# Local attention: the bias of 18 late score tiles is added by VectorE from a true-order copy

**Profile.** How to read it: one execution, slowest core, us unless ns; L and a number is a source line. 1 busy time by engine, 2 the same in 40 slices (tenths; PEclk the granted TensorE clock), 3 DMA queues, 4 the chain that set the end, 5 groups by cost and what they waited for, 6 DMA issues and landing times.

```text
span 356.2 us, 5257 instructions; the slowest of 8 cores (350.3 to 356.2 us)
## 1 busy us (share of the span) xinstructions
PE 302.3 (85%) x1928; PEld 243.7 (68%) x1928; DVE 196.8 (55%) x665; ACT 156.6 (44%) x248; POOL 104.7 (29%) x99
## 2 busy tenths in 40 slices
PE   0899999987499699796976989998979889979991
PEld 0489877787377577574864868886858667767781
DVE  1720102479877648838753768777731107562865
ACT  2344344600265568361301745524426465663760
POOL 2458300222316104540625102423147000610331
PEclk9999999999889699898555999999999999976996
DMA  7799600000000000014113113813730000000001
GB/s 200 224 213 275 128 3 3 0 2 0 2 0 0 1 2 0 0 26 90 34 20 69 21 18 76 149 31 61 159 100 0 2 2 0 0 0 2 0 29 31
DMA packets 40178, 17.58 MB, mean 49 GB/s; under 512 B 28788, under 2 KB 37080, under 8 KB 40152
## 3 DMA queue, kind: packets, MB, share of 16 engines
q1 hardware_dynamic: 35656, 10.08, 13.9%
q0 software_dynamic: 4208, 6.51, 8.1%
q10 hardware_dynamic: 288, 0.65, 0.6%
HBM read 12.09 MB, written 0.55 MB: 35 GB/s over the span
## 4 chain that ended last, share of the span: by engine, by line
PE 54%; DVE 21%; POOL 10%; issue 6%; ACT 4%; DMA 2%; POOLq 0%; ACTq 0%; DVEq 0%
PE ps L1094 6%; PE ps L437 4%; PE ps L91 4%; PE ps L1120 4%; PE ps L92 3%; PE ps L93 3%; DVE z L353 3%; PE ps L1101 3%; POOL rstd L278 3%; DVE ps L1223 3%; POOL hid_lo L793 3%; PE ps L1069 3%; DVE stats L259 2%; PE ps L698 2%; PE ps L697 2%
## 5 line engine op out<-in xcount | busy, mean ns | idle before, releaser
L1173 ACT ACTIVATE prob<-ps 128x512 f32<-128x512 f32 (+2 forms) x64 | 35.6, 559 | 42.5 <-PE ps L1101 41.0
L697 PE MATMUL ps<-hid_hi,h 128*128 128x512 f32 x128 | 53.0, 414 | 1.1 <-POOL hid_lo L793 1.0
L278 POOL TENSOR_TENSOR rstd<-rstd,minus_half 128x4 f32<-128x4 f32 x18 | 18.6, 1036 | 116.6 <-DVE rstd L265 116.6
L698 PE MATMUL ps<-hid_lo,h 128*128 128x512 f32 x128 | 52.2, 408 | 0.0
L1223 DVE CUSTOM_DVE_ANT_0 ps<-ps,bias_q 128x224 f32<-128x224 f32 (+6 forms) x128 | 43.6, 397 | 11.7 <-PE ps L1069 11.4
L1069 PE MATMUL ps<-kcat,q_apart 128*128 128x224 f32 (+6 forms) x128 | 28.2, 319 | 5.1 <-DMA q_apart<-qcat 2.8
L759 ACT ACTIVATE hid_hi<-ps,ff_scale 128x512 fp32r<-128x512 f32 x32 | 22.3, 696 | 21.4 <-PE ps L698 21.2
L793 POOL TENSOR_TENSOR hid_lo<-gelu,hid_hi 128x512 fp32r<-128x512 f32 x16 | 20.6, 1314 | 37.4 <-ACT gelu L763 37.4
L697 PEld LDWEIGHTS ps<-hid_hi,h 128*128 128x128 f32 x128 | 25.2, 197 | 9.3 <-POOL hid_lo L793 2.8
L1101 PEld LDWEIGHTS ps<-qcat,k_apart 128*128 128x128 f32 x152 | 26.5, 190 | 5.1
L385 PE MATMUL ps<-ident,xn 128*128 128x128 f32 x32 | 9.0, 375 | 24.2 <-DVE xn L284 19.6
(11 more groups left out here) (161 smaller groups left out, 689.1 us busy)
## 6 DMA issues: line engine op xcount, KB each, us to landing
h<-in_L_h1t POOLq DMA_DIRECT2D x2, 1024.0 KB, 13.1
h<-in_L_h2t POOLq DMA_DIRECT2D x2, 1024.0 KB, 14.1
q_apart<-qcat SPq DMA_DIRECT2D x32, 64.0 KB, 2.2
k_apart<-kcat SPq DMA_DIRECT2D x16, 88.0 KB, 2.8
bias_k_lo_raw<-bias_by_distance SPq DMA_DIRECT2D x2, 512.0 KB, 12.2
k_apart<-kcat SPq DMA_DIRECT2D x16, 64.0 KB, 2.1
wk_raw<-in_L_WK ACTq DMA_DIRECT2D x1, 512.0 KB, 3.7
x<-in_x SPq DMA_DIRECT2D x2, 256.0 KB, 6.0
```

Of the source, the lines that this page charges most:

```text
L278: nc.gpsimd.tensor_tensor(rstd[:, cols], rstd[:, cols], minus_half[:, :], ALU.pow).then_inc(rstd_ready, 1)
L697: pe.matmul(ps[:, bank, :], w[:, k, o * P:(o + 1) * P], hid_hi[i][src][:, k, :], start=(k == 0), stop=False)
L698: return pe.matmul(ps[:, bank, :], w[:, k, o * P:(o + 1) * P], hid_lo[i][src][:, k, :], start=False, stop=(k == NB - 1))
L1173: nc.scalar.activation(prob[:, k % SLOTS, cols], ps[:, ring_bank(step), cols], ACT.Exp).then_inc(prob_ready, 1)
```

**Starting point.**

| | us |
|---|---|
| median of 3 runs | 358.31 (356.24 to 359.07) |
| the profiled execution's own time | 358.04 |
| its span, slowest core (core 2) | 356.2 (cores 350.3 to 356.2) |
| PE busy in the span | 302.3 (85%) |
| DVE busy | 196.8 (55%) |
| ACT busy | 156.6 (44%) |
| POOL busy | 104.7 (29%) |
| the 18 tiles of the change, from the first's scores to the last weighing (core 2) | about 256.4 to 290.3 |

**Computes.**

```python
scores = jnp.einsum('bhnd,bhnod->bhno', q, K_all) * scale
scores = scores + pos_bias.T[None, :, None, :]
scores = jnp.where(valid[None, None], scores, -jnp.inf)
alpha = jax.nn.softmax(scores, axis=-1)
out = jnp.einsum('bhno,bhnod->bhnd', alpha, V_all)
```

**Modification.** Eighteen score tiles, pairs p = 0, 1, 2 of round 2 with u = 2 and 3 and of all of round 3, get no bias matmuls. VectorE reads their scores in PSUM, adds the bias in float32 and writes the sum to `prob` in SBUF, and ScalarE takes the exponential in place there. The bank is then free after VectorE's addition. The bias comes from a second copy of the table in HBM, reversed, so that reading it along the diagonals gives the rows in true order; four DMAs load three pairs each for either half of the heads into parts of `bias_k_hi` and `bias_k_lo` that nobody reads any more, once the tiles of rounds 0 and 1 are done. The reversed row is made by a VectorE copy in the first layer. The step "project_out" of the first half moves from 2.6 to 2.7, and its four tail steps from 2.7 to 2.78 and on.

```diff
-            act.wait_ge(table_out, 16)
+            act.wait_ge(table_out, 2 * 16)
...
+            dve.wait_ge(bias_row_ready, 1)
+            nc.vector.tensor_copy(bias_back, backwards(bias_row)).then_inc(bias_back_ready, 1)
...
+            at(2.07, "late_bias")
             at(2.5, "flat_turn", 0)
-            at(2.6, "project_out", 0)
+            at(2.7, "project_out", 0)
             for k in range(TAIL):
-                at(2.7 + 0.15 * k, "tail", WA, 0, k)
+                at(2.78 + 0.15 * k, "tail", WA, 0, k)
...
+        BIASED = [s for s in order if s[0] == "prob" and s[3] < 3 and (s[1] == 3 or s[1] == 2 and s[2] >= U // 2)]
+        BIASED_AT = {s: k for k, s in enumerate(BIASED)}
+
+        def late_bias(pair):
+
+            half = (bias_k_hi, bias_k_lo)[pair // 4]
+            flat_at = f32(half[:, 4 + pair % 4, :])
+            back = backwards(flat_at)
+            return bass.AP(back.tensor, back.offset, [list(back.ap[0]), [0, 2], list(back.ap[-1])])
+
...
+            if before in BIASED_AT:
+                pe.wait_ge(biased, BIASED_AT[before] + 1)
+            elif before[0] == "prob":
                 pe.wait_ge(prob_ready, PROB_AT[before] + 1)
...
+            elif what == "late_bias":
+
+                sp.wait_ge(probs_mm, 2 * 4 * U)
+                sp.wait_ge(table_out, 2 * 16)
+                for half, into in enumerate((bias_k_hi, bias_k_lo)):
+                    for k in range(2):
+                        sp.dma_start(f32(into[KB * k:KB * (k + 1), 4:7, :]),
+                                     bass.AP(table.tensor, H1 * TAB + P - KB + (8 * half + k) * TAB,
+                                             [[1, KB], [2 * TAB, 3], [1, KWIN]])).then_inc(bias_late_in, 16)
...
-                for k, bias in enumerate((bias_k_hi, bias_k_lo)):
+                for k, bias in enumerate(() if step in BIASED_AT else (bias_k_hi, bias_k_lo)):
...
-                                   start=False, stop=True, skip_group_check=True)
+                                   start=step in BIASED_AT, stop=True, skip_group_check=True)
...
-                act.wait_ge(probs_mm, k + 1)
-                if k >= SLOTS and p == 0:
-                    act.wait_ge(pv_mm, (k - SLOTS) // 8 + 1)
-                nc.scalar.activation(prob[:, k % SLOTS, cols], ps[:, ring_bank(step), cols], ACT.Exp).then_inc(prob_ready, 1)
+                if step in BIASED_AT:
+                    act.wait_ge(biased, BIASED_AT[step] + 1)
+                    scores = prob[:, k % SLOTS, cols]
+                else:
+                    act.wait_ge(probs_mm, k + 1)
+                    scores = ps[:, ring_bank(step), cols]
+                    if k >= SLOTS:
+                        act.wait_ge(pv_mm, (k - SLOTS) // 8 + 1)
+                nc.scalar.activation(prob[:, k % SLOTS, cols], scores, ACT.Exp).then_inc(prob_ready, 1)
...
+            elif step in BIASED_AT:
+
+                _, r, u, p = step
+                k = PROB_AT[step]
+                if BIASED_AT[step] == 0:
+                    dve.wait_ge(bias_late_in, 4 * 16)
+                dve.wait_ge(probs_mm, k + 1)
+                dve.wait_ge(pv_mm, (k - SLOTS) // 8 + 1)
+                nc.vector.tensor_tensor(prob[:, k % SLOTS, :].rearrange("p (a j) -> p a j", a=2),
+                                        ps[:, ring_bank(step), :].rearrange("p (a j) -> p a j", a=2),
+                                        late_bias(4 * ROUNDS[r][1] + p), ALU.add).then_inc(biased, 1)
...
-                sp.dma_start(table, bias_row).then_inc(table_out, 16)
+                sp.dma_start(table[0], bias_row).then_inc(table_out, 16)
...
+                sp.wait_ge(bias_back_ready, 1)
+                sp.dma_start(table[1], bias_back).then_inc(table_out, 16)
```

More of the change, by code:

```diff
@@ L165, in build @@
         missing, bias_row = place("missing", 4 * K, TAB, parts=H1), place("bias_row", 5 * K, TAB, parts=H1)
+        bias_back = place("bias_back", 5 * K + 512, TAB, parts=H1)
         wk_hi, wk_lo = place("wk_hi", 8 * K, H0 * DK, dt=F32R), place("wk_lo", 9 * K, H0 * DK, dt=F32R)
@@ L229, in build @@
         bias_hi_ready, bias_ready = sem("bias_hi_ready"), sem("bias_ready")
+        bias_back_ready, bias_late_in, biased = sem("bias_back_ready"), sem("bias_late_in"), sem("biased")
         wa_w_scaled, wa_w_hi, wa_w_ready, bq_scaled = (sem(s) for s in ("wa_w_scaled", "wa_w_hi", "wa_w_ready", "bq_scaled"))
@@ L928, in ring_free @@
             before = users[-1]
-            if before[0] == "prob":
+            if before in BIASED_AT:
+                pe.wait_ge(biased, BIASED_AT[before] + 1)
+            elif before[0] == "prob":
                 pe.wait_ge(prob_ready, PROB_AT[before] + 1)
@@ L1457 @@
     out = nc.dram_tensor("out_x", (N, D), F32, kind="ExternalOutput").ap()
-    table = nc.dram_tensor("bias_by_distance", (H1, TAB), F32).ap()
+    table = nc.dram_tensor("bias_by_distance", (2, H1, TAB), F32).ap()
     build(nc, aps, out, table)
```

**Forecast.** The chain of waits around the changed tiles was taken to run mostly through TensorE. Losing 1.5 us at the turn of xn and winning some 2.8 us behind it took the 358.3 us median to 357.0 us, range 354.0 to 360.8.

**Effect.** Change in run time: -0.65%.

The changed kernel takes 355.71 us (median of 20 runs, 353.75 to 357.57) against 358.01 us for the kernel before it (20 runs). The ratio is 0.9935, 95% interval 0.9916 to 0.9954: faster by 0.65%, or 2.3 us. Ratios, intervals and the times of the experiments are of executions in the usual state of the chip; a program on 8 cores has a second, slower one.

A forecast was written before the change was run, and what follows sets the result against it.

The forecast's parts named there:

- within 1%: Outcome class for the whole kernel: time within 1% of the kernel before, chance 0.70; faster 0.17, slower 0.13.
- The removed work: Eighteen changed tiles on TensorE: two bias passes take 0.47 us per tile, at most 8.5 us, most not reaching the end.
- The norm chain: First half's normalisation, project_out through z and x to xn on VectorE and GpSimd: z ready some 3 us later.
- The additions of round 3: On VectorE, from u = 0, p = 2 on: they stand in line behind its 5.82 us wait for x.
- The turn of xn: TensorE's turn of xn, at 277.59 us before, comes near 279.1 us: 1.5 us lost there.
- Behind the turn 2.8 us: After TensorE's turn of xn: shorter tiles win some 2.8 us.
- The last four tiles: Behind the stretch's last but one weighing: 5.3 us before, 3.6 us with additions, exponentials and hand-overs in a row.
- the net is a gain of about 1.3 us: Whole kernel: 1.5 us lost at the turn of xn against some 2.8 us won behind it.
- The late bias: 786 KB in four DMAs, issued at about 244.0 us, wanted at 257.2 us: expected just in time.
- The second store of the table in the first layer: First layer: the store of the second table is off the path; no size given.

**Why the prediction had the direction right and the size too small.**

**The outcome.** Forecast were 357.0 us, a gain of 1.3 us, and "within 1%" as likeliest; measured were 355.71 us against 358.01 us, a gain of 2.3 us (ratio 0.9935, 0.9916 to 0.9954). Direction, range and the likeliest class held. The size was short, and one cause was missing. That the forecast came this near is partly luck: what it reckoned with gave 0.80 us at equal clock, and the other 1.5 us are, by difference, the clock's, which it did not mention.

**The main cause of the measured gain is where TensorE's clock is low, not the work that left TensorE.** In the profiled execution of the kernel before, every core lost time to the 1.2 GHz level behind 250 us: five cores 1.56 us (43.22 instead of 41.66 us in the stretch from a mark ahead of the changed tiles to the next feed-forward block), three cores 4.4 us (65.9 instead of 61.5 us behind that stretch), and one of the five another 1.2 us there. In the profiled execution of the changed kernel TensorE is granted the low level on all eight cores within 266 to 276 us, where it would wait for the normalisation anyway, and on seven cores that costs nothing: 40.87 us with it, and 40.89 us with spare matmuls that kept the clock up. The eighth fell three times and took 43.60 us. Behind the stretch no core fell again before its last few microseconds. This execution, with 353.75 us, is the fastest of 20, and where a typical one loses its 2.0 us more was not seen. With the idle places of both kernels filled by spare matmuls, so that no core left 2.4 GHz from 200 us to near the end, the change was worth 0.80 us (41.68 against 40.88 us); in their timed executions the mean over the cores differs by 0.7 us (0.2 to 1.1). The filled kernel before alone was as fast against the kernel before (ratio 0.9923) as the change is, although it does more work.

**The removed work.** The prediction put the 18 tiles' bias passes at 8.5 us at most and let most of them vanish. TensorE's busy time fell by 9.0 us, VectorE's rose by 11.2 us, and of the time 0.80 us were won at equal clock.

**The norm chain.** The prediction followed a chain from project_out over z (its result with the bias added on VectorE), x and xn (the sum and its normalised form, on GpSimd and VectorE) to TensorE's turn of xn. It said that project_out behind a weighing, and one addition ahead of its tail, make z 3 us later: it came 3.06 us later against a common mark (2.77 to 5.83 us), and xn 3.07 us later (16.62 to 19.69 us). It said that the additions of round 3 stand behind VectorE's wait for x: they do, and the third tile of that round is added right behind the statistics of x. The turn of xn was to come 1.5 us later and came 1.0 us later (18.3 to 19.3 us). It is less than 3 us because xn had 1.7 us to spare before: there, as after the change, the turn began when VectorE had read another result (`flat`, the weighed values divided by their sums) out of the PSUM bank that it needs, and after the change `flat` itself stands on VectorE behind the additions that waited for x. That this chain sets the pace was shown by two runs. With project_out and its tail put back earlier, the stretch took 39.5 us instead of 40.9 us, but the clock then fell once more further on and cost 1.1 to 1.6 us on the seven cores that had won the time. With the turn of xn moved behind a weighing, it took 40.3 us and the kernel 353.57 us (ratio 0.9825).

**The terms that were mis-sized.** Behind the turn 2.8 us were to be won; from the turn to the next block it was 1.76 us (12.72 to 10.96 us). The last four tiles behind the last but one weighing were put at 3.6 us and took 4.6 us (5.3 us before): the fourth pair's tile, still with both its bias passes, stands on TensorE between the weighing and the first of them, so that VectorE's first addition starts 1.5 us behind the weighing. The turn, put 0.5 us too late, took back part of that: 0.8 us net at equal clock, where 1.3 us were forecast.

**The step that failed** is the sum itself: "the net is a gain of about 1.3 us" had no term for the clock. The page of the kernel before showed the place to look: a digit below 9 in the PEclk line of a kernel that keeps TensorE busy, and 2.34 us of idle time ahead of a run of matmuls that all wait for it. The clocks of the cores one by one show that the slowest cores are those that fall late: the four with a fall near 316 us have spans of 354.6 to 356.2 us, the others 350.3 to 353.3 us.

**The late bias.** "Just in time" held: VectorE waited 0.2 to 0.3 us for it on the two cores where it waited at all, in front of a longer wait for GpSimd. The second store of the table in the first layer cost nothing that shows: the cores come to the mark ahead of the changed tiles at 245.6 to 248.7 us before and at 246.1 to 249.3 us after, and a cost below some 1 us would be hidden in that spread. The order move alone gave the same ratio as the whole change, 0.9935 (0.9910 to 0.9960), but with a stretch of 43.7 us, longer than before. In its profile the rest behind the stretch is 61.5 to 61.8 us on all eight cores, so what it won is that no core met the late low clock, which the slowest core pays for.

The Trainium skill, in "TensorE: Matmul & The Clock Gate", section "What's actually happening", tells that the array's clock has two levels, that recent activity sets them, and that the window in which activity is counted "doesn't reset when your kernel starts". This case's traces are in line with it: cores whose stretches match within 0.1 us at equal clock fell at different places, five near 260 us and three near 316 us.

**What stays open.** How much of the 1.5 us beyond the 0.80 us is due to the order and how much to the bias was not parted: each of them moves the low clock. Why the later turn won 1.1% over the changed kernel, when its stretch is only 0.55 us shorter, was not found; its four executions have a slowest core only 1.7 us above the mean of the eight, the changed kernel's twenty 2.9 us. And as the one profiled execution of the changed kernel is its fastest, the places where its other executions lose time are not known.

**What to carry to other kernels.**

Before you price work taken from TensorE, list the granted clock of each core over the places where TensorE idles: a low stretch is paid for in full where TensorE is the pace, and is free where it waits for another engine anyway. A change of a few microseconds can win or lose mostly by moving that place, so compare two kernels at equal clock, by spare matmuls in the gaps, before crediting the work. And where an engine walks one list, an addition placed behind its wait for another engine's chain is only as fast as that chain: moving the chain's join (here the turn of xn) behind a weighing took another 0.55 us out of the stretch, beside the 0.80 us of the removed work.

**What the runs showed of the hardware.**

- The granted clock fell after short waits: behind 1.25 and 0.87 us, one soon after the other, in the kernel before (five of eight cores), and behind one wait of 2.34 us ahead of small matmuls (three of eight, and for a shorter time one of the five). The same waits stand on the cores that did not fall there. Spare 512-column matmuls in the waits, three to nine in each for the kernel before and two to nine for the changed one, kept 2.4 GHz on all eight cores from 200 us to near the end.
- With only the stretch filled, two cores of the changed kernel were at 1.2 GHz near 317 to 327 us and lost 4.4 us there; in the profiled execution without fill all cores had fallen earlier and none fell there. Whether avoiding the one fall brings the other is not shown by one execution of each.
- A VectorE addition of 128x512 in float32 out of PSUM with a reversed and broadcast operand took 0.69 us; the addition of z, of the same size and without the reversal, took 0.68 us in the same trace.
